# Expert rows loaded into quarters of the partitions and turned in 32x32 squares on VectorE

**Profiler page.** One profiled execution on the slowest core, in us unless ns is written; L12 is line 12 of the kernel. 1 busy time (PEld: TensorE's weight loads), 2 busy tenths in 40 slices (PEclk: granted clock), 3 DMA queues, 4 the chain that ended last, 5 costly groups with the idle time before them and its releaser, 6 DMA issues.

```text
span 1563.8 us, 31992 instructions
## 1 busy us (share of the span) xinstructions
PE 1471.7 (94%) x8922; PEld 1250.2 (80%) x8923; DVE 725.1 (46%) x1555; ACT 495.6 (32%) x982; POOL 678.5 (43%) x1135
## 2 busy tenths in 40 slices
PE   4999999999999947999999999999999999999998
PEld 2666666666666636999999999999999999899998
DVE  4578777777777642222222222222222222245556
ACT  3345444444444402222222222222222222211111
POOL 3457744435343340457242444444444220545553
PEclk8799999999999758999999999999999999999999
DMA  4022421113222235442334433444332442256664
GB/s 183 18 87 73 165 109 72 72 72 113 102 72 73 80 128 189 138 137 80 131 133 137 137 131 133 134 137 137 132 123 87 137 137 81 79 154 212 192 201 154
DMA packets 76009, 190.01 MB, mean 122 GB/s; under 512 B 10451, under 2 KB 12500, under 8 KB 73268
## 3 DMA queue, kind: packets, MB, share of 16 engines
q1 hardware_dynamic: 54260, 99.28, 19.2%
q0 software_dynamic: 21696, 90.06, 16.9%
HBM read 116.80 MB, written 72.50 MB: 121 GB/s over the span
## 4 chain that ended last, share of the span: by engine, by line
PE 75%; DVE 12%; issue 5%; POOL 3%; ACT 2%; another core or an unknown queue 1%; DMA 1%; SPq 1%; DVEq 0%; ACTq 0%; POOLq 0%
PE bank L1357 35%; PE bank L1391 19%; PE bank L616 6%; PE bank L641 4%; PE bank L1327 4%; DVE smax L888 3%; PE bank L1368 3%; PE bank L654 2%; PE bank L623 2%; DVE soft L891 1%; PE bank L671 1%; POOL w_lo L209 1%; ACT soft_t L533 1%; DVE x L936 1%
## 5 line engine op out<-in xcount | busy, mean ns | idle before, releaser
L1357 PE MATMUL bank<-w_hi,x_hi 128*128 (+1 forms) x1144 | 289.5, 334 | 1.6 <-POOL w_lo L209 1.6
L1357 PE MATMUL bank<-w_hi,x_lo 128*128 (+1 forms) x1144 | 277.8, 324 | 0.0
L1357 PE MATMUL bank<-w_lo,x_hi 128*128 (+1 forms) x1144 | 277.6, 324 | 0.0
L205 POOL CAST w_hi<-w_raw 128x352 fp32r<-128x352 f32 x144 | 62.1, 479 | 449.8 <-PE bank L1357 449.8
L1447 DVE SCALAR_TENSOR_TENSOR act<-silu,row_w,bank 128x352 f32<-128x352 f32 x111 | 64.4, 581 | 319.8 <-ACT silu L1299 305.8
L1299 ACT ACTIVATE silu<-bank 128x352 f32<-128x352 f32 x143 | 66.5, 465 | 454.9 <-PE bank L1357 421.2
L1357 PEld LDWEIGHTS bank<-w_lo,x_hi 128*128 128x128 f32 x1144 | 200.2, 188 | 0.0
L1357 PEld LDWEIGHTS bank<-w_hi,x_lo 128*128 128x128 f32 x1144 | 200.1, 188 | 0.0
L1357 PEld LDWEIGHTS bank<-w_hi,x_hi 128*128 128x128 f32 x1144 | 193.3, 189 | 1.9 <-POOL w_lo L209 1.9
L1391 PE MATMUL bank<-w_hi,a_hi 128*128 (+3 forms) x429 | 170.0, 396 | 1.2 <-DVE a_lo L1435 1.2
L1391 PE MATMUL bank<-w_hi,a_lo 128*128 (+3 forms) x429 | 169.5, 395 | 0.0
(11 more groups left out here) (184 smaller groups left out, 2376.2 us busy)
## 6 DMA issues: line engine op xcount, KB each, us to landing
xr<-expert_rows SPq DMA_DIRECT2D x111, 264.0 KB
y_rows<-y SPq DMA_DIRECT2D x111, 256.0 KB, 2.0
w_raw<-in_w POOLq DMA_DIRECT2D x18, 1408.0 KB, 7.0
w_raw<-in_w POOLq DMA_DIRECT2D x18, 512.0 KB, 8.1
x_sb<-in_x SPq DMA_DIRECT2D x16, 256.0 KB
x_res<-in_x SPq DMA_DIRECT2D x16, 256.0 KB
x_rows<-x SPq DMA_DIRECT2D x16, 256.0 KB, 3.7
x_rows<-row SPq DMA_DIRECT2D x16, 256.0 KB
```

The lines of the kernel that those rows point to most:

```text
L1357: last = nc.tensor.matmul(to[:, 0:WIDTH], xx[jt][:, d, :], w[d][half][:, cols], start=(d == 0 and xx is x_hi and w is w1_hi), stop=(d == D ...
```

**Timings so far.**

| what | value |
|---|---|
| time, median of 3 runs | 1550.06 us (1544.55 to 1550.38) |
| span of the profiled execution | 1563.8 us |
| TensorE matmul busy | 1471.7 us, 94% |
| VectorE busy | 725.1 us, 46% |
| ScalarE busy | 495.6 us, 32% |
| GpSimd busy | 678.5 us, 43% |
| chain that ended last: TensorE, VectorE, waits for nothing shown | 75%, 12%, 5% |
| moved from and to HBM | 190.01 MB, 76009 packets, mean 122 GB/s |

**Computes.**

```python
x = x + tanh(g_xattn) * xattn(layernorm(x), ctx, pos, pos)
xf = layernorm(x)
probs = softmax(xf @ gate_w.T)
routing_weights, selected = top_k(probs, 6)
combine[t, selected] += routing_weights
act = silu_and_mul(einsum('th,eoh->teo', xf, w1))
moe_out = einsum('te,tei,ehi->th', combine, act, w2)
shared_out = silu_and_mul(xf @ shared_w1.T) @ shared_w2.T
x = x + tanh(g_ffn) * (moe_out + shared_out)
```

**Patch.** In HBM the order of the features within each row changes, so that each quarter of the row (128 entries) holds 32 features of each of the four chunks. The gate's weights are put in the same order. Four transfers per tile bring one quarter of each row to 32 partitions, in pieces of 512 bytes; the 16 weights of each row come by a fifth transfer to a tile of their own. VectorE transposes all 32x32 squares of the 128x512 tile in one instruction, from SBUF to SBUF, before it does `meta`. ScalarE and VectorE then make the high and low parts from SBUF, and ScalarE does the high part ahead of the copy of y out of PSUM. TensorE's four transposes are gone.

```diff
@@ normalised_row (VectorE, first phase)
-                v.tensor_scalar(row[j][:, 0:D], x1[:], mean2[:, 0:1], rstd2[:, 0:1], ALU.subtract, ALU.mult)\
-                    .then_inc(row_done, 1)
+                v.tensor_scalar(row[j][:, 0:D].rearrange("p (q c e) -> p c q e", q=4, c=DC),
+                                x1[:].rearrange("p (c q e) -> p c q e", c=DC, q=4), mean2[:, 0:1], rstd2[:, 0:1],
+                                ALU.subtract, ALU.mult).then_inc(row_done, 1)
@@ phase_b
-        xr = two("xr", [P, ROW])
+        xr = two("xr", [P, D])
+        xw = two("xw", [P, EXPERTS])
+        x_t = sb(st, "x_t", [P, DC, P])
@@ SyncE
+            def quarters(j, of):
+                for q in range(4):
+                    sp.dma_start(xr[j][32 * q:32 * q + 32, :].rearrange("t (i n) -> t i n", i=4),
+                                 of[:, P * q:P * (q + 1)].rearrange("(i t) n -> t i n", t=32)).then_inc(x_in[j], 16)
             def load(t, j, n):
...
-                waits_apart(sp, passed, (x_mm, t - 1), (meta_done, t - 1))
-                sp.dma_start(xr[j][:], rows[bass.ds(first, P), :]).then_inc(x_in[j], 16)
+                waits_apart(sp, passed, (x_turned, t - 1), (meta_done, t - 1))
+                quarters(j, rows[bass.ds(first, P), 0:D])
+                sp.dma_start(xw[j][:], rows[bass.ds(first, P), D:ROW]).then_inc(xw_in[j], 16)
@@ ScalarE
             def x_high(t, j, n, before):
-                act_e.wait_ge(x_mm, t + 1)
+                act_e.wait_ge(x_turned, t + 1)
                 need(act_e, h_mm, before)
-                a.activation(x_hi[j][:].rearrange("p c n -> p (c n)"), x_bank[:], ACT.Copy).then_inc(x_hi_done, 1)
+                a.activation(x_hi[j][:], x_t[:], ACT.Copy).then_inc(x_hi_done, 1)
...
             def one_step(i, at):
-                if live(i, -2) and routed(i, -2):
-                    y_out_of_psum(*at(-2))
...
                     x_high(t, j, n, before)
+                if live(i, -2) and routed(i, -2):
+                    y_out_of_psum(*at(-2))
@@ TensorE
-            def transpose_x(t, j, n):
-                pe.wait_ge(x_in[j], 16 * (n + 1))
-                need(pe, x_lo_done, t)
-                for c in range(DC):
-                    last = nc.tensor.transpose(x_bank[:, c * P:(c + 1) * P], xr[j][:, c * P:(c + 1) * P], ident)
-                last.then_inc(x_mm, 1)
...
-                if starts_tile(i, 1):
-                    transpose_x(*tile(i, at, 1))
@@ VectorE
+            def turn_x(t, j, n):
+                dve.wait_ge(x_in[j], 4 * 16 * (n + 1))
+                need(dve, x_lo_done, t)
+                v.transpose(x_t[:].rearrange("p c (i t) -> p i c t", i=4),
+                            xr[j][:].rearrange("p (i c e) -> p i c e", i=4, c=DC)).then_inc(x_turned, 1)
             def x_low(t, j, n):
                 dve.wait_ge(x_hi_done, t + 1)
-                v.tensor_tensor(x_lo[j][:].rearrange("p c n -> p (c n)"), x_bank[:],
-                                x_hi[j][:].rearrange("p c n -> p (c n)").bitcast(F32), ALU.subtract)\
-                    .then_inc(x_lo_done, 1)
+                v.tensor_tensor(x_lo[j][:], x_t[:], x_hi[j][:].bitcast(F32), ALU.subtract).then_inc(x_lo_done, 1)
...
                 if starts_tile(i, 1):
+                    turn_x(*tile(i, at, 1))
                     if routed(i, 1):
                         meta(*at(1))
                     x_low(*tile(i, at, 1))
@@ host, order of the gate's weights
-        "gate_w": chunks(arr("L0_ffn_gate_w").T),
+        "gate_w": chunks(arr("L0_ffn_gate_w").T.reshape(DC, 4, 32, EXPERTS).transpose(1, 0, 2, 3).reshape(D, EXPERTS)),
```

More of the change, by code:

```diff
@@ L1099, in phase_b @@
         x_in = [sem(f"xr_in{j}") for j in range(2)]
+        xw_in = [sem(f"xw_in{j}") for j in range(2)]
         y_out = [sem(f"y_out{j}") for j in range(2)]
@@ L1103, in phase_b @@
         o_out = [sem(f"o_out{j}") for j in range(2)]
-        x_mm, x_hi_done, x_lo_done, meta_done = (sem(n) for n in ("x_mm", "xe_hi_done", "xe_lo_done", "meta_done"))
+        x_turned, x_hi_done, x_lo_done, meta_done = (
+            sem(n) for n in ("x_turned", "xe_hi_done", "xe_lo_done", "meta_done"))
         silu_done, act_done, a_mm, a_hi_done, a_lo_done, y_done = (
@@ L1109, in phase_b @@
         passed, passed_pool, passed_dve = sem("passed"), sem("passed_pool"), sem("passed_dve")
-        x_bank, g_bank, u_bank, a_bank, y_bank = bank[0:5]
+        g_bank, u_bank, a_bank, y_bank = bank[1:5]
         y_banks = (bank[5], bank[6], bank[4])
@@ L1173, in first_row @@
                 return sp.value_load(table[0:1, bass.ds(g * T_N + T_ROW, 1)], min_val=0, max_val=ROWS - BLOCK)
+            def quarters(j, of):
+                for q in range(4):
+                    sp.dma_start(xr[j][32 * q:32 * q + 32, :].rearrange("t (i n) -> t i n", i=4),
+                                 of[:, P * q:P * (q + 1)].rearrange("(i t) n -> t i n", t=32)).then_inc(x_in[j], 16)
             def load(t, j, n):
                 if isinstance(t, int) and t >= BLOCKS:
-                    sp.wait_ge(x_mm, t - 1)
-                    sp.dma_start(xr[j][:, 0:D], x2_rows[t - BLOCKS]).then_inc(x_in[j], 16)
+                    sp.wait_ge(x_turned, t - 1)
+                    quarters(j, x2_rows[t - BLOCKS])
                     return
                 first = first_row(t)
-                waits_apart(sp, passed, (x_mm, t - 1), (meta_done, t - 1))
-                sp.dma_start(xr[j][:], rows[bass.ds(first, P), :]).then_inc(x_in[j], 16)
+                waits_apart(sp, passed, (x_turned, t - 1), (meta_done, t - 1))
+                quarters(j, rows[bass.ds(first, P), 0:D])
+                sp.dma_start(xw[j][:], rows[bass.ds(first, P), D:ROW]).then_inc(xw_in[j], 16)
             def store(t, j, n):
@@ L1400, in one_step @@
             def one_step(i, at):
-                if i == 0:
-                    transpose_x(0, 0, 0)
                 if live(i, -2):
@@ L1423, in meta @@
                 waits_apart(dve, passed_dve, (act_done, t - 1), (w1_made, 8 * (e + 1)))
-                dve.wait_ge(x_in[j], 16 * (n + 1))
-                v.tensor_copy(row_w[j][:], xr[j][:, bass.ds(e + ROW_W, 1)]).then_inc(meta_done, 1)
+                dve.wait_ge(xw_in[j], 16 * (n + 1))
+                v.tensor_copy(row_w[j][:], xw[j][:, bass.ds(e, 1)]).then_inc(meta_done, 1)
+            def turn_x(t, j, n):
[3 more added lines that the diff above has]
+                            xr[j][:].rearrange("p (i c e) -> p i c e", i=4, c=DC)).then_inc(x_turned, 1)
             def x_low(t, j, n):
                 dve.wait_ge(x_hi_done, t + 1)
-                v.tensor_tensor(x_lo[j][:].rearrange("p c n -> p (c n)"), x_bank[:],
-                                x_hi[j][:].rearrange("p c n -> p (c n)").bitcast(F32), ALU.subtract)\
-                    .then_inc(x_lo_done, 1)
+                v.tensor_tensor(x_lo[j][:], x_t[:], x_hi[j][:].bitcast(F32), ALU.subtract).then_inc(x_lo_done, 1)
             def a_low(g, j, n):
@@ L1478, in one_step @@
                 if i == 0:
+                    turn_x(0, 0, 0)
                     meta(0, 0, 0)
```

**Forecast.** The prediction took TensorE to set the pace from about 620 us on. From 1550 us it took 71 us for the removed transposes and gave back 5 us for the start and last stretch: 1484 us, between 1468 and 1512.

**After the run.** New time over old: 0.9715, so faster.

The changed kernel takes 1508.68 us (median of 4 runs, 1500.2 to 1514.73) against 1550.22 us before (4 runs, 1544.55 to 1555.44): 0.9715 of the time, with an interval of 0.9674 to 0.9756. It is faster by 41.5 us, where 66 were forecast.

The account below looks back on a forecast made before the run.

Parts of the forecast that it names:

- the sign: Whole kernel: faster by over 0.5% at chance 0.88, within 0.5% at 0.05, slower by over 0.5% at 0.07.
- What bounds the kernel: From about 620 us on, TensorE sets the pace, busy all 540.00 us from 660 us and 207.83 of the last 213.
- The size of it: The four transposes of each tile's expert rows hold TensorE 0.56 us; over 127 tiles 71 us go.
- the upper bound of 1512 us: Upper end of the range for the whole kernel's time, forecast at 1484 us, between 1468 and 1512.
- The end: Last stretch: DMA share is 0.58 and gathers may be waited for sooner; shares a 5 us allowance with the start.
- The allowance for the start: Later start of the first tile, taken together with the last stretch: 5 us off the gain.
- The danger named for a slower end: Small packets arrive late, VectorE stands behind them, steps grow from 6.7 to 7.0 us: 1583 us; slower by over 0.5%: 0.07.

**Why the sign and the range were right, and the gain too large.**

**What bounds the kernel: right.** The prediction said that TensorE sets the pace from about 620 us on, and counted as gain all that leaves it. Over 90 routed steps (steps 20 to 109 of 143) the step went from 607.2 / 90 = 6.75 to 562.7 / 90 = 6.25 us while TensorE stayed without idle time. With four transposes per tile put back that wait for nothing and that nobody reads, the kernel took 1546.68 us, 1.0011 of the time of the old kernel run beside it (1545.81 us). The main cause of the measured gain is that these transposes left TensorE, 0.43 us for each tile of the routed part.

**The size of it: wrong.** The prediction took 0.56 us per tile and 71 us in all, from the start of the weight loads of one group of transposes to the start of those of the next (900.68 to 901.24 us). Weight loads run ahead of the matmuls, and the lead is not constant. In the trace of before (timeline) the first transpose of the rows began 0.23 us after its weight load, the first one of the activation 0.11 us after its own:

```profile
900.68 0.59 PEld L1327 LDWEIGHTS bank<-const,xr 128*128 128x128 f32 x4
...
900.91 0.60 PE L1327 MATMUL bank<-const,xr 128*128 128x128 f32 x4
...
901.24 0.36 PEld L1368 LDWEIGHTS bank<-const,act 128*128 128x128 f32 x3
901.35 0.49 PE L1368 MATMUL bank<-const,act 128*128 128x128 f32 x3
```

By the starts of the matmuls it is 901.35 - 900.91 = 0.44 us, and the transposes put back measured 0.429 (90 steps of 601.3 us in all against 562.7). Over 127 tiles that is 54 to 56 us, 15 to 17 less than the 71.

**A gain that was not foreseen.** The routed step got shorter by 0.49 us, not by 0.43. Before, 27 of the 90 steps took 6.86 us instead of 6.67, as the 24 matmuls of `up` took 0.18 us more in them, and some others took 6.74; after the change neither is there, which is about 6 us over the 90 steps. They did not return with the transposes put back or with one transfer per tile, and moving the old kernel's tiles by 2048 bytes in SBUF did not take them away. What causes them is not settled. That the measured time lies below the upper bound of 1512 us owes something to luck: without these 6 us it would have been about 1515 us, an estimate from the median of 1508.68.

**The end: wrong by omission.** The prediction asked whether VectorE has room in a routed step, and it has: a turn of 0.70 us ends long before anything is needed. It did not ask the same of the steps of the shared blocks, and looked there only at DMA. In every second one of those VectorE has to sum the gathered rows and write the output, then turn the next tile, wait for ScalarE's high part, make the low part of the features, and only then make the low part of the activation, for which TensorE waits. In the 30 steps of that stretch 195.6 us became 197.7, where 15 tiles at 0.44 us would have given 6.6 us back. With both parts of the activation made first, on ScalarE and on VectorE, and nothing else changed, the stretch takes 190.6 us. So the order of the work cost 7 us there, all that the removed transposes were worth. Some 1.5 us of it is the granted clock: in one of these steps TensorE waited 1.80 us for the low part of the activation and then ran at 0.50 (1.2 GHz) for a while, and the step took 9.85 us, where an earlier one with a wait of 1.62 us, at full clock, took 8.31.

A second wait was left out too: when the shared blocks begin, TensorE waits for GpSimd to split their weights. It waited 1.62 us before and 2.50 after, so that work taken off TensorE just there only made the wait longer, and GpSimd's last seven subtractions took 6.77 us in place of 6.33. Behind this wait the clock fell to 0.50 as well, and the next step took 7.83 us in place of 6.26. These 1.6 us stay with the other order, and they are the rest of the difference: 195.6 - 6.6 + 1.6 = 190.6 us.

**The allowance for the start: right in kind.** It was 5 us together with the last stretch. The first 20 steps gained 3.8 us where 20 tiles at 0.49 would make 9.8. One transfer per tile in place of four shortened the fourth to the sixth step by 3.1 us: the four hold SyncE's queue, in which the padding writes stand too, for 1.9 to 2.9 us per tile where the one takes 0.36, and TensorE stood still for 2.31 us. The first step took 8.38 us instead of 6.49, as it ran at a granted clock of 0.50 (1.2 GHz) for its first 6.1 us, and before the change for 2.0 us.

**The danger named for a slower end: absent.** It was that small packets arrive late and steps grow to 7.0 us. A packet of the queue took 43 ns on average where 89 was taken as the upper bound. There were more of them than the 640 per routed tile that were counted: each further transfer also brought 16 of its own (with one transfer of 128 rows and one of the weights the queue had 70244 packets, 144 more per routed tile than the 54260 before). Still, with a single transfer of 2048-byte rows the routed steps took 562.7 us, exactly as with the four.

Together, in the second phase: 44.5 us from routed steps 20 to 109, 3.8 from the first twenty, -2.5 from the steps behind them, hence 45.8 us. The medians show 41.5 (0.9674 to 0.9756 of the time). The difference of 4 us is not explained by a run; it is smaller than the scatter of the first phase, whose length differs by up to 20 us between traces of kernels in which it is alike.

**What to carry to other kernels.**

Work taken from the engine that never idles was gained in full here, but its size is read from the starts of its matmuls, not of its weight loads, which run ahead by a varying lead. When work moves to an engine with room on average, walk its list in every kind of step, the last stretch above all: what matters is how much stands ahead of the result that the bounding engine waits for. There the order alone may decide: the same work with the awaited result first gave back 7 us. And look for the places where the bounding engine already waits for another: there nothing is gained, and the longer wait can cost clock too.

**What the runs showed of the hardware.**

**VectorE and GpSimd hold each other up when VectorE reads both inputs from SBUF.** The subtraction that makes x_lo read one input from PSUM before and reads both from SBUF now. By tile (count, then the least, median and longest duration in ns). Before:

```profile
L1429 DVE TENSOR_TENSOR x_lo<-bank,x_hi x127: 680/692/693, 597.2 to 1538.6; 128x512 fp32r<-128x512 f32 x127
```

After:

```profile
L1437 DVE TENSOR_TENSOR x_lo<-x_t,x_hi x127: 691/693/1701, 577.9 to 1474.2; 128x512 fp32r<-128x512 f32 x127
```

The slow ones are those that begin while GpSimd splits weights: 0.80 us on average beside its copies of 352 columns, 1.23 us beside its subtractions of 352 columns and 1.52 us beside those of 512, 0.69 us with GpSimd idle. Before the change it was 0.69 us beside the copies and the subtractions of 352 columns; none began beside one of 512. The amount is not fixed: in the kernel with the transposes put back it was 0.72 us beside the subtractions of 512 columns. GpSimd's own subtractions of 352 columns grew from 937 to 991 ns on average. The Trainium skill says so (SBUF — State Buffer, "Who interferes with whom"): a VectorE instruction with two inputs in SBUF contends with a GpSimd instruction that reads SBUF, and one with at most one SBUF input, outside the modes that use two ports, does not. The trace agrees with both halves: 0.80 to 1.52 us beside GpSimd's work with both inputs in SBUF, and 0.69 us with one in PSUM.

One case went further. In the kernel with a_lo made first in the shared steps, two of these subtractions, both in routed steps, whose order that kernel leaves as it was, took 4.71 us (timeline, VectorE and then GpSimd):

```profile
997.47 4.71 DVE L1440 TENSOR_TENSOR x_lo<-x_t,x_hi 128x512 fp32r<-128x512 f32 x1
...
993.60 6.37 POOL L209 TENSOR_TENSOR w_lo<-w_raw,w_hi 128x352 fp32r<-128x352 f32 x7
999.92 1.72 POOL L217 CAST w_hi<-w_raw 128x512 fp32r<-128x512 f32 x3
```

Each lengthened its step by 1.9 us, as TensorE waited 1.58 us for a_lo. GpSimd's subtractions there take 0.9 us each and the copies 0.6, so VectorE's instruction lasted beside several of them. That it waited for them is read from the times; no run took GpSimd's work away. The kernels with the transposes put back and with one transfer each show one of 4.20 us, the changed kernel none. Moving an operand out of PSUM can thus cost an engine far more than its own duration suggests.

**After some waits TensorE's granted clock fell.** The four longest waits of TensorE in the second phase of the changed kernel took 2.31, 2.50, 1.62 and 1.80 us, in this order. Behind the second and the fourth the clock was 0.50 (1.2 GHz) for a while, which cost about 1.5 us each; behind the first and the third it stayed at 1.00. The length of the wait alone does not sort these four.

**The turn is cheap.** 128x512 float32 values in 32x32 squares took VectorE 701 to 715 ns, about as long as a subtraction of the same size beside an idle GpSimd (691 to 694 ns), with a destination in runs of 32. TensorE needed 0.43 us for the same tile in four transposes. For bf16 the Trainium skill (VectorE: DVE Perf Modes, "The three transpose paths") puts one 128x128, in 32x32 blocks, on VectorE at 311 ns and on TensorE at 390 ns; by float32 rows of this case, a quarter of the tile is 0.18 us on VectorE within one instruction and 0.11 us on TensorE among other matmuls. No run here has bf16.
